# Second attention layer of a graph network: messages one turn early, norm one turn late, two buffers each

**Trace summary.** How to read it: one execution, slowest core, us unless ns; L and a number is a source line. 1 busy time by engine, 2 the same in 40 slices (tenths; PEclk the granted TensorE clock), 3 DMA queues, 4 the chain that set the end, 5 groups by cost and what they waited for, 6 DMA issues and landing times.

```text
span 2190.8 us, 35353 instructions
## 1 busy us (share of the span) xinstructions
PE 1492.1 (68%) x8270; PEld 1084.3 (49%) x8270; DVE 1433.7 (65%) x4945; ACT 1108.9 (51%) x2948; POOL 1025.3 (47%) x979
## 2 busy tenths in 40 slices
PE   7566558888888888944445423443333499999998
PEld 3454435555556555633333323343333366666665
DVE  8999967777777777645454546555555366666665
ACT  0788736566666665623333311111111188888887
POOL 2566664554455555146666567777777400000000
PEclk9777769999999999965555555657666699999999
DMA  4578723333333333111111113333333455555553
GB/s 114 223 291 311 290 86 96 109 97 95 95 104 105 101 102 102 56 32 41 40 40 41 35 52 59 59 58 58 59 59 59 100 169 173 176 180 175 173 180 107
DMA packets 134581, 246.61 MB, mean 113 GB/s; under 512 B 33626, under 2 KB 47583, under 8 KB 131596
## 3 DMA queue, kind: packets, MB, share of 16 engines
q1 hardware_dynamic: 94540, 195.11, 25.8%
q0 software_dynamic: 40000, 51.04, 11.7%
HBM read 118.09 MB, written 123.17 MB: 110 GB/s over the span
## 4 chain that ended last, share of the span: by engine, by line
PE 43%; DVE 19%; issue 16%; POOL 9%; ACT 8%; DMA 2%; DVEq 1%; POOLq 0%; ACTq 0%; SPq 0%
PE pb L1545 9%; PE pb L1537 8%; POOL xs_room L799 5%; POOL agg_tab L813 4%; PE pb L1493 4%; PE pb L1405 4%; PE pb L1431 3%; PE pb L1416 3%; PE pb L1518 3%; PE pb L1417 3%; DVE a_stat L912 2%; PE pb L1494 2%; PE pb L1530 2%; ACT ar L1601 2%; DVE ar L905 2%
## 5 line engine op out<-in xcount | busy, mean ns | idle before, releaser
L701 POOL DMA_INDIRECT xin<-in_x_dram,slots_a x200 | 225.7, 1128 | 263.3 <-issue 238.3
L1518 PE MATMUL pb<-msg,same 128*128 128x128 f32 x800 | 152.6, 378 | 283.2 <-DVE msg L1255 252.0
L1518 PEld LDWEIGHTS pb<-msg,same 128*128 128x128 f32 x800 | 148.1, 290 | 287.4 <-issue 287.4
L799 POOL DMA_INDIRECT xs_room<-x_tab,slots_d x200 | 195.8, 979 | 63.0 <-issue 60.9
L1545 PE MATMUL pb<-w2m,hid_room 128*128 128x128 f32 x1568 | 201.1, 282 | 0.0
L1545 PEld LDWEIGHTS pb<-w2m,hid_room 128*128 128x128 f32 x1568 | 182.4, 192 | 22.2 <-issue 22.2
L1537 PE MATMUL pb<-agg,w1m 128*128 128x512 f32 x392 | 186.4, 598 | 1.5 <-ACT agg L1806 1.5
L813 POOL DMA_INDIRECT agg_tab<-xs_room,e_rows x100 | 157.6, 1576 | 39.0 <-issue 29.9
L1794 ACT COPY xs_room<-pb 128x512 f32<-128x512 f32 x25 | 14.6, 585 | 309.8 <-PE pb L1518 297.1
L1811 ACT ACTIVATE hid_room<-pb,b 128x512 f32<-128x512 f32 x196 | 134.7, 687 | 68.1 <-PE pb L1537 68.1
L1431 PE MATMUL pb<-w2g,xx_t 128*128 128x130 f32 x800 | 116.2, 288 | 72.0 <-issue 61.7
(11 more groups left out here) (238 smaller groups left out, 3720.9 us busy)
## 6 DMA issues: line engine op xcount, KB each, us to landing
g_tab<-same SPq DMA_DIRECT2D x23, 1105.0 KB, 4.3
agg_tab<-same SPq DMA_DIRECT2D x29, 872.0 KB, 6.2
ax<-in_x_dram SPq DMA_DIRECT2D x98, 256.0 KB, 2.7
x_tab<-ar SPq DMA_DIRECT2D x98, 256.0 KB, 2.1
ar<-agg_tab SPq DMA_DIRECT2D x98, 256.0 KB, 2.9
out_dram<-xin SPq DMA_DIRECT2D x98, 256.0 KB, 2.2
ax<-x_tab SPq DMA_DIRECT2D x50, 256.0 KB, 2.7
ae<-x_tab SPq DMA_DIRECT2D x48, 256.0 KB, 2.7
```

Of the source, the lines that this page charges most:

```text
L701: gp.indirect_dma_start(out=rows[:, k, j], out_offset=None, in_=x, in_offset=bass.IndirectOffsetOnAxis(ap=slots_a[:, k, j, c:c + 1], axis= ...
L799: gp.indirect_dma_start(out=rows[:, k, j], out_offset=None, in_=x1_tab, in_offset=bass.IndirectOffsetOnAxis(ap=slots_d[:, k, j, c:c + 1], ...
L1518: last = te.matmul(pb[k][0:P, j * D:(j + 1) * D], same4[:, k, i, j * P:(j + 1) * P], msg2[:, i, 0:D], start=(i == 0), stop=(i == U - 1))
```

**Timings so far.**

- time, median of 3 runs: 2193.19 us (2192.64 to 2193.57)
- the profiled execution: 2192.56 us, span 2190.8 us
- TensorE matmuls busy: 1492.1 us (68%)
- VectorE busy: 1433.7 us (65%)
- ScalarE busy: 1108.9 us (51%)
- GpSimd busy: 1025.3 us (47%)
- DMA, mean: 113 GB/s

**Task.**

```python
def gat_layer(x, W, a, src, dst, n_nodes, concat):
    h = x @ W
    s_src = h @ a[:f]
    s_dst = h @ a[f:]
    score = s_src[src] + s_dst[dst]
    edge_e = jnp.exp(-jax.nn.leaky_relu(score, ALPHA))
    rowsum = jax.ops.segment_sum(edge_e, src, num_segments=n_nodes)
    msg = jax.ops.segment_sum(edge_e[:, None] * h[dst], src, num_segments=n_nodes)
    h_prime = msg / (rowsum[:, None] + EPS)
    return jax.nn.elu(h_prime) if concat else h_prime
...
h = gat_layer(x_, W2, a2, src, dst, N, False)
h = jnp.where((deg == 0.0)[:, None], x, h)
return jax.nn.elu(h)
...
x = _layernorm(x + _L0_gnn_ref(x, edge_index, ...))
```

**Modification.**

`msg2` and `agg2` get two buffers each, picked by the turn's parity; `msg2` takes the room of `hot`, a tile of an earlier stage. In turn t VectorE now makes the scores and messages of turn t + 1, the mean and the elu sum of turn t - 1 and the norm's bias of turn t - 2. ScalarE puts other work between its four copies of sums: the exponential of the scores of turn t + 1, that of the mean of turn t - 1, the norm of turn t - 2, and behind the last copy the norm's log and exponential of turn t - 1. GpSimd scatters the rows of turn t - 2 where it had scattered those of t - 1. The edge stage behind uses the first buffer of `msg2` alone.

```diff
-        msg2 = sb("msg2", [P, U, D + 1])
-        agg2 = sb("agg2", [P, U, D + 1])
+        msg2 = hot[:].rearrange("p w u f -> p (w u f)").bitcast(F32)[:, 0:2 * U * (D + 1)].rearrange("p (w u f) -> p w u f", w=2, u=U)
+        agg2 = sb("agg2", [P, 2, U, D + 1])
...
                     get_g(turn + 2, k)
-                if not isinstance(turn, int) or turn >= 1:
-                    put_x1(turn - 1, 1 - k)
+                if not isinstance(turn, int) or turn >= 2:
+                    put_x1(turn - 2, k)
...
+            def layer2(turn, k, use):
+                more = not isinstance(turn, int) or turn < TURNS - 1
+                if more:
+                    scores2_of(turn + 1, 1 - k, use + k)
+                if not isinstance(turn, int) or turn > 0:
+                    mean2(turn - 1, 1 - k)
+                if not isinstance(turn, int) or turn > 1:
+                    l2_bias_of(turn - 2, k)
+                if more:
+                    messages2(turn + 1, 1 - k)
+                    same_keys(turn + 1, 1 - k, turn + (TURNS + 2))
+                if not isinstance(turn, int) or turn > 0:
+                    sum2(turn - 1, 1 - k)
...
-                    te.matmul(o, same_of[k][:, j], msg2[:, j], start=True, stop=False)
-                    te.matmul(o, carry_of[k][:, j], agg2[:, (j - 1) % U], start=False, stop=True).then_inc(agg_psum, 1)
+                    prior = agg2[:, k, j - 1] if j else agg2[:, 1 - k, U - 1]
+                    te.matmul(o, same_of[k][:, j], msg2[:, k, j], start=True, stop=False)
+                    te.matmul(o, carry_of[k][:, j], prior, start=False, stop=True).then_inc(agg_psum, 1)
...
+                copy_agg2(0)
+                if not isinstance(turn, int) or turn < TURNS - 1:
+                    exp_scores2(turn + 1, 1 - k)
+                copy_agg2(1)
                 if not isinstance(turn, int) or turn > 0:
-                    norm2(turn - 1, 1 - k)
+                    exp_h2(turn - 1)
+                copy_agg2(2)
+                if not isinstance(turn, int) or turn > 1:
+                    norm2(turn - 2, k)
+                copy_agg2(3)
+                if not isinstance(turn, int) or turn > 0:
+                    rstd2(turn - 1, 1 - k)
```

More of the change, by code:

```diff
@@ L773, in layer2 @@
                     get_g(turn + 2, k)
-                if not isinstance(turn, int) or turn >= 1:
-                    put_x1(turn - 1, 1 - k)
+                if not isinstance(turn, int) or turn >= 2:
+                    put_x1(turn - 2, k)
             layer2(0, 0, 0)
[L778 to L782, removed]
+            layer2(1, 1, 0)
+            with pool.Fori(1, TURNS // 2 - 1) as pair:
+                for k in range(2):
+                    layer2(pair * 2 + k, k, None)
+            for turn in range(TURNS - 3, TURNS):
+                layer2(turn, turn % 2, None)
+            put_x1(TURNS - 2, 1)
             put_x1(TURNS - 1, 0)
@@ L1143, in l2_bias_of, with messages2, mean2 @@
                 v.scalar_tensor_tensor(l2_b[:, w], l2_mom[:, w, :, 0], -1.0, l2_rs[:, w], ALU.mult, ALU.mult).then_inc(ln_bias_ready, 1)
-            def layer2(turn, k, use):
+            def messages2(turn, k):
                 dve.wait_ge(e2_ready, turn + 1)
                 for j in range(U):
-                    last = v.tensor_scalar(msg2[:, j, 0:D], g[:, k, j, 0:D], msg2[:, j, D:D + 1], None, ALU.mult)
+                    last = v.tensor_scalar(msg2[:, k, j, 0:D], g[:, k, j, 0:D], msg2[:, k, j, D:D + 1], None, ALU.mult)
                 last.then_inc(msg_ready, 1)
[L1150 to L1153, removed]
+            def mean2(turn, k):
                 dve.wait_ge(agg_ready, (turn * U) + (T + U + 1))
-                v.tensor_scalar(rs2[:, 0], agg2[:, :, D], 1e-16, None, ALU.add).then_inc(rsum_step, 1)
+                v.tensor_scalar(rs2[:, 0], agg2[:, k, :, D], 1e-16, None, ALU.add).then_inc(rsum_step, 1)
                 dve.wait_ge(rsum_step, turn + T + 1)
@@ L1158, in layer2, with sum2 @@
                 dve.wait_ge(rsum_ready, turn + T + 1)
-                v.tensor_tensor(h2[:], agg2[:, :, 0:D], rs2[:, 1].unsqueeze(2).broadcast_to([P, U, D]),
+                v.tensor_tensor(h2[:], agg2[:, k, :, 0:D], rs2[:, 1].unsqueeze(2).broadcast_to([P, U, D]),
                                 ALU.mult).then_inc(hp_ready, 1)
-                if not isinstance(turn, int) or turn < TURNS - 1:
-                    scores2_of(turn + 1, 1 - k, use + k)
+            def sum2(turn, k):
                 dve.wait_ge(l2_exp, turn + 1)
@@ L1179, in layer2 @@
                 last.then_inc(ln_moments, 1)
+            def layer2(turn, k, use):
[11 more added lines that the diff above has]
+                    sum2(turn - 1, 1 - k)
             same_keys(0, 0, TURNS + 1)
             scores2_of(0, 0, 0)
+            messages2(0, 0)
             pipelined(dve, layer2)
+            mean2(TURNS - 1, 0)
+            l2_bias_of(TURNS - 2, 1)
+            sum2(TURNS - 1, 0)
             l2_bias_of(TURNS - 1, 0)
@@ L1254, in edge_messages @@
                 for j in range(U):
-                    last = v.tensor_scalar(msg2[:, j, 0:D], ea[:, k, j], 0.0, simt[:, 1, j:j + 1], ALU.max, ALU.mult)
+                    last = v.tensor_scalar(msg2[:, 0, j, 0:D], ea[:, k, j], 0.0, simt[:, 1, j:j + 1], ALU.max, ALU.mult)
                 last.then_inc(emsg_ready, 1)
@@ L1517, in edges @@
                     for i in range(U):
-                        last = te.matmul(pb[k][0:P, j * D:(j + 1) * D], same4[:, k, i, j * P:(j + 1) * P], msg2[:, i, 0:D],
+                        last = te.matmul(pb[k][0:P, j * D:(j + 1) * D], same4[:, k, i, j * P:(j + 1) * P], msg2[:, 0, i, 0:D],
                                          start=(i == 0), stop=(i == U - 1))
@@ L1741, in _, with exp_scores2 @@
             ahead_to_chunks(act, layer1_first, layer1)
-            def exp_scores2(turn):
+            def exp_scores2(turn, k):
                 act.wait_ge(sc2_ready, turn + 1)
-                a.activation(msg2[:, :, D], sc2[:, 0], ACT.Exp, scale=-1.0).then_inc(e2_ready, 1)
+                a.activation(msg2[:, k, :, D], sc2[:, 0], ACT.Exp, scale=-1.0).then_inc(e2_ready, 1)
             def norm2(turn, w):
@@ L1756, in layer2, with copy_agg2, exp_h2, rstd2 @@
                     copy_slots_b(turn + 2, k)
-                for j in range(U):
+                def copy_agg2(j):
                     act.wait_ge(agg_psum, turn * U + (T + j + 1))
-                    a.copy(agg2[:, j], pb[3][0:P, 0:D + 1]).then_inc(agg_ready, 1)
-                if not isinstance(turn, int) or turn > 0:
-                    norm2(turn - 1, 1 - k)
+                    a.copy(agg2[:, k, j], pb[3][0:P, 0:D + 1]).then_inc(agg_ready, 1)
+                copy_agg2(0)
+                if not isinstance(turn, int) or turn < TURNS - 1:
+                    exp_scores2(turn + 1, 1 - k)
+                copy_agg2(1)
+                if not isinstance(turn, int) or turn > 0:
+                    exp_h2(turn - 1)
[5 more added lines that the diff above has]
+                    rstd2(turn - 1, 1 - k)
+            def exp_h2(turn):
                 act.wait_ge(hp_ready, turn + (T + 1))
                 a.activation(hex2[:], h2[:], ACT.Exp).then_inc(l2_exp, 1)
-                if not isinstance(turn, int) or turn < TURNS - 1:
-                    exp_scores2(turn + 1)
+            def rstd2(turn, k):
                 act.wait_ge(ln_moments, turn + (CHUNKS + 1))
@@ L1775, in _ @@
             copy_slots_b(1, 1)
-            exp_scores2(0)
+            exp_scores2(0, 0)
             pipelined(act, layer2)
+            exp_h2(TURNS - 1)
+            norm2(TURNS - 2, 1)
+            rstd2(TURNS - 1, 0)
             norm2(TURNS - 1, 0)
```

**Effect.** Run time went down by 1.6%.

The changed kernel took 2159.12 us (median of 4 runs, 2155.92 to 2161.27), against 2193.38 us before: a ratio of 0.9842, with a 95% interval of 0.9825 to 0.9859. So it is 34 us faster, where 57 were forecast, and the time lies above the forecast range of 2122 to 2154 us.

What follows compares the result with a forecast made beforehand. GpSimd's transfers bound the layer at 10.4 us a turn: 982 us plus 206 gives 1188, plus 29 gives 1217 against 1280.5. That 63 us gain, less about 6, is some 57, so 2136 us, range 2122 to 2154.

Steps and rivals of the forecast that it cites:

- The ring: Second attention layer: messages, four matmul-and-copy steps, mean, exponential, elu sum and moments, then next messages; 12.43 us a turn, cut by the change.
- The pace of GpSimd: Second attention layer: GpSimd's eight transfers bound a turn at 10.4 us; 160 x 1.29 = 206 us until the last gather.
- slower issues: Layer's transfers: about 6 us taken off the 63 us gain for slower issues under a busier VectorE and waits not seen.
- The start and the end of the layer: First normed rows about as before, near 982 us; after the last gather, sums, mean, norm and store take about 29 us.
- A new ring through the in-order lists of ScalarE and VectorE: Norm and log hold up the next copies, forming a ring through GpSimd of about 12.8 us a turn; kernel near 2202 us.

**Why the prediction was right in its mechanism and wrong in its size.**

**The ring was cut, and GpSimd became the bound: right.** Before, the next messages came after the moments of the turn, and a turn of 12.43 us was a chain through all engines, in which the matmuls waited up to 5.7 us for messages. After, they do not, and GpSimd issues its indirect transfers with gaps of 0.3 us and no longer waits. This is the main cause of the measured 34 us: a turn fell from 12.43 to 11.26 us, which over 20 turns is 23 us. Most of the rest is that one turn fewer lies between the first scatter and the last gather, 20 in place of 21: five groups of gathers, where it had been four, now go ahead of the first scatter, and the layer's start became only 2 us longer by it. With the messages made early alone, and the norm left in its old turn, the kernel took 2162.7 us against 2159.1 for the whole change, so it was the messages that opened the ring. The prediction had named both halves together.

**The pace of GpSimd at 1.29 us a transfer, 10.4 us a turn: the step that failed.** From the first scatter to the end of the last gather's slot there are 160 transfers, forecast at 160 x 1.29 = 206 us (20 turns of the forecast's own 10.4 us would be 208). They took 1212.97 + 1.25 - 989.21 = 225 us, or 1.41 each. In each turn two of the eight issues took 1.48 and 1.43 us in place of about 0.98 and 0.96: each started while VectorE ran an operation with two SBUF inputs, and was held until that ended. That is 0.5 + 0.47 = 0.97 us a turn, and about 19 us over 20 turns. With one operand of each of these two operations moved to PSUM, and nothing else changed, the issues went back to 0.98 and 0.97 us, a turn to 10.31 us and the kernel to 2141.6 us: that is the pace that was forecast. With the two operations cut into four pieces each, so that no single one lasts long, the kernel took 2146.6 us, though VectorE then worked more.

The prediction had named slower issues, and allowed "about 6" us for them and for unseen waits together; the held issues alone took 19. The sign stood in a row it used: the first scatter of a turn before the change took 1.17 us, while the same elu step was running. In the layer ahead of this one, gathers of 1.42 and 1.49 us in the kernel before show it more plainly:

```profile
706.46 0.69 DVE L905 SCALAR_TENSOR_TENSOR ar<-ae,ax 128x512 f32<-128x512 f32 x1
706.60 1.42 POOL L701 DMA_INDIRECT xin<-in_x_dram,slots_a  x1 [8.16 <-issue]
...
708.28 0.69 DVE L1029 TENSOR_TENSOR hid_room<-agg,rsum 128x512 f32<-128x512 f32 x1
708.32 1.49 POOL L701 DMA_INDIRECT xin<-in_x_dram,slots_a  x1 [0.30 <-issue]
```

The mean of a line's issues was read as the cost of one; it is the cost of one under the collisions of that schedule, and a new schedule has new ones.

**Why the collisions come in every turn.** In each of the 20 turns the third scatter took 1.48 or 1.49 us and the second gather 1.31 to 1.44. By the waits in the timeline this is not chance. Once GpSimd is the bound, VectorE's list starts from GpSimd's own events. The product for `h2` follows the landing of the last gather, for which VectorE waits about 3 us a turn, and so begins just ahead of the third scatter (1104.38 and 1104.45 us). The first elu step waits for the scattered buffer to come free (its 1.42 us of idle time, ended by SyncE), and so begins just ahead of the second gather (1108.72 and 1108.82 us). The same two meet turn after turn.

**The start and the end of the layer: mis-sized.** The first scatter was forecast "about as before", at 982 us, and came at 989.21. Of the difference 3.4 us lie ahead of the layer, whose first gather started that much later in this execution. The rest is the layer's start: one more group of gathers goes ahead of the first scatter now, and it waited 2.84 us for its indices. From the last gather's slot to the last scatter's landing, 29 us were forecast, a term for which no row was given, and it was 1246.80 + 2.12 - 1214.22 = 34.7 us. There VectorE's elu sums of the last two turns waited 3.62 and 4.13 us for one of the two `x1s` buffers to be scattered and freed, a wait that the sum left out. It is in the timeline of the changed kernel:

```profile
1228.54 0.69 DVE L1166 SCALAR_TENSOR_TENSOR x1s<-hex,xs_room 128x512 f32<-128x512 f32 x1 [3.62 <-SPq L546]
...
1236.58 0.69 DVE L1166 SCALAR_TENSOR_TENSOR x1s<-hex,xs_room 128x512 f32<-128x512 f32 x1 [4.13 <-SPq L546]
```

Together: 7 us of the start, 19 of the pace and 6 of the end, less the allowance of 6, are within 1 us the 25 us by which this execution (2161.27 us) was above the forecast of 2136.

**A new ring through the in-order lists of ScalarE and VectorE, 12.8 us a turn, which the prediction held against itself: did not form.** GpSimd never waited over 0.3 us in the steady turns.

**What to carry to other kernels.**

When a ring is cut, the next bound is the engine that then runs without gaps, and its cost per instruction has to be read from rows in which it met what it will meet then: look at the longest and shortest issue of a line, not only its mean, and at what ran beside the long ones. Where GpSimd's indirect transfers are the bound, keep long VectorE operations with two SBUF inputs out of their way: put one input in PSUM if a bank is free, or cut the operation into pieces. Where GpSimd has waits to spare, the first does not move the time: with one input of each of the two operations in PSUM, the kernel before took 2194.1 us against 2195.5. When a change has two halves, run a half alone: here the early messages gave the whole gain, and the late norm was not run without them.

**What the runs showed of the hardware.**

In the steady turns of the changed kernel six of eight indirect transfers took GpSimd 0.95 to 1.03 us to issue, and the two that started under a VectorE operation of 0.69 us with two SBUF inputs took up to 1.49 us. The product for `h2` ended at 1104.38 + 0.69 = 1105.07 us and the held issue at 1104.45 + 1.48 = 1105.93, 0.86 us later; for the elu step the difference is 1110.25 - 1109.41 = 0.84 us, and it was 0.84 to 0.86 in all 20 turns. The hold thus ends with the VectorE operation and the rest of the issue follows. These two VectorE operations kept their 0.69 us, held issue beside them or not.

The trace of the kernel before shows two limits of this, ahead of this layer:

```profile
710.12 0.96 POOL L701 DMA_INDIRECT xin<-in_x_dram,slots_a  x1 [0.30 <-issue]
710.13 0.71 DVE L1037 SCALAR_TENSOR_TENSOR hid_room<-hid_room 128x512 f32<-128x512 f32 x1
...
907.21 0.43 DVE L1035 TENSOR_SCALAR hid_room<-hid_room 128x512 f32<-128x512 f32 x1 [0.82 <-ACT hid_room L1669]
907.35 1.14 POOL L711 DMA_INDIRECT g_tab<-g2s,slots_c  x1 [0.30 <-issue]
```

The first operation has two SBUF inputs, but the issue started together with it and was not held (0.96 us). The second has a single SBUF input, and the issue behind it was held all the same: it ended at 908.49 us, 0.85 after the operation. Under the first step of the moments (`BATCH_NORM_STATS2`), also with one SBUF input, issues in the changed kernel's layer took 0.95 to 0.98 us. So two SBUF inputs are what the runs here varied, and not the only case; which operations with one input hold an issue, and why, was not tried.

The Trainium skill, in "SBUF — State Buffer", section "Who interferes with whom", states that a VectorE instruction with two SBUF inputs contends with a GpSimd instruction that reads SBUF, since its second input comes through the read interface that the two share. The traces agree: the issue took 1.48 us with both inputs in SBUF, 0.98 with one moved to PSUM. The same section tells of a probe in which `tensor_tensor` did not stall DMA; here a `tensor_tensor` did hold the issue of indirect transfers, by 0.5 us, and for these the measurement decides. That their indices, which lie in SBUF, are what GpSimd reads is argued and not shown: no run here moved them.
